# Two attention loops rolled so that value halves stand back to back, and self-attention's bank work split around them

## The chip, the core and the metric

The kernel runs on one core of one Trainium2 chip. The metric is device microseconds for one execution of the whole program. TensorE (PE) multiplies and writes to PSUM, eight banks of 128 x 512 fp32 numbers here; ScalarE (ACT) and VectorE (DVE) read PSUM; GpSimd (POOL) works on SBUF; SyncE (SP) issues the transfers. The engines run their own instruction lists and meet at semaphores.

## The reference

64 sequences of 64 tokens, 256 wide, float32, pass through two layers:

```python
x = x + xattn(layernorm(x), ctx)     # 16 heads of 128, keys and values from ctx (8 kv heads)
x = x + ffn(layernorm(x))            # rmsnorm, self-attention below, then 8 experts, top 2

q, k, v = h @ wq, h @ wk, h @ wv     # 16 query heads, 4 kv heads of 128
q, k = rmsnorm(q) * qnorm_w, rmsnorm(k) * knorm_w
q, k = rope(q), rope(k)              # the first 64 of 128 channels turned: rot*cos + rotate_half(rot)*sin
attn = softmax(where(causal, q @ k.T / sqrt(128), min))
x1 = x + (attn @ v) @ wo             # then x1 + sum over experts of combine * (silu(gate) * up) @ wd
```

Softmax, the norms and the products are all wanted in float32 accuracy.

## The kernel before

The 4096 rows are 32 tiles of 128 (two sequences each). Two tiles make a group of 256 rows, for which projections are made; a pass is four steps (t = 0 to 3, one tile each), and eight passes make a loop, of which the first and last are unrolled. Cross-attention runs to about 648 us of the span, self-attention from 668 to 1458, then the experts in eight chunks of 512 rows.

A product in float32 accuracy is three products of fp32r (`mm3`): high by high, high by low, low by high. So every result that is multiplied again is split: ScalarE copies it out of PSUM as the high part, VectorE subtracts and writes the low part. PSUM holds `b_score` (two banks), `b_pv` (two), `b_proj` (two), `b_out` and `b_misc`.

A step n on TensorE (`step`, L834) goes: transposes of the probabilities of tile n into `b_pv` (L756); the scores of tile n+1; projections for a later group, in `b_proj`, numbered "banks" j of which two are live at a time; value half 0 (`prob_v`, L761: probabilities times V for eight heads, into `b_pv`); half 1 of the out-product of tile n−1 (16 products for 8 heads); value half 1, into `b_pv` again once both readers have taken half 0 (`u_hi`, `u_lo`); half 0 of the out-product of tile n. "Even" and "odd" steps are those of t.

A group of self-attention has twelve banks: 0 and 1 keys, 2 to 9 queries, 10 and 11 the two tiles' V; ahead of bank 0 stands the Gram product of the norm's sum of squares (`project_gram`). Odd steps make the Gram product, the keys and four query banks, even steps the other four query banks and V. `bank_free` (L607) sets what a bank waits for: the readers of the bank two before it. Keys are read by VectorE (`read_keys`, L1525; its products are at L1532), queries and V by ScalarE. Banks 0, 2, 3, 6, 7 hold channels to be turned. For each, SyncE swaps halves by DMA into `mask_rot` (`swap`, L390), VectorE multiplies by the cosine (`turn`, L1509), GpSimd multiplies the swapped copy by the sine (L1792) and adds (`rotate`, L1784).

VectorE's other work: the low parts (L1310), maxima and shifts of scores, sums (`softmax_shift`, `softmax_sum`), `norm_group` and `scales` (root of the mean square by Newton steps at L241 to L246, for the next group's rows and the queries' and keys' factors), and the tail of a tile: two sums of out-product and residual (L1458, L1459) and, in cross-attention, a layer norm (L1469 to L1474). GpSimd divides the probabilities by their sums (`normalise`, L1776). Every engine's list is written by its own `step`, so the order of calls there is the order of work. No planner moves anything.

## Time and profile before

| | |
|---|---|
| median of 3 runs (lowest, highest) | 1767.64 us (1766.38, 1769.42) |
| the profiled execution | 1766.91 us, span 1765.1 us, granted clock 0.989 |
| TensorE, weight loads | busy 1696.6 us (96%), 1532.1 us (87%) |
| VectorE, ScalarE, GpSimd | 1271.7 us (72%), 791.1 us (45%), 645.0 us (37%) |

Busy shares say which engine is full, not where the time is lost. In the timelines a line is a run of like instructions of one engine, with its start, its busy time and, in brackets, the idle time ahead of it with what ended it. The spacing of starts tells more of TensorE than durations, as its products overlap.

### The profile page before, as it was taken

To read this page: it belongs to the slowest core of one execution; us is meant where nothing else is said; L and a number is where in the kernel's file an instruction comes from. 1 tells how busy PE (TensorE), PEld (TensorE's weight loads), DVE (VectorE), ACT (ScalarE), POOL (GpSimd) and SP (SyncE) were. 2 spreads that over 40 slices of the span, in tenths; PEclk is the share of its full clock that TensorE was granted. 3 is DMA by queue.
4 is the path that set the end of the run, shared out by engine and by line. 5 is a ranking of instruction groups with operands and counts; after the bars stand their busy time and mean duration, and the time that the engine had idled before them with its cause. 6 is when DMAs were issued, how large, how long until landed. Compare 5 with 4: busy or idle time off the path is not lost.

```text
span 1765.1 us, 35101 instructions
## 1 busy us (share of the span) xinstructions
PE 1696.6 (96%) x12005; PEld 1532.1 (87%) x12005; DVE 1271.7 (72%) x3002; ACT 791.1 (45%) x1636; POOL 645.0 (37%) x504
## 2 busy tenths in 40 slices
PE   6999999999999997899999999999999999999998
PEld 6898988988988877799999999999999987888887
DVE  4577777767777676677676777777677678877776
ACT  4444444444444443344444444444444454444443
POOL 0111111111111107554445554444455516656655
PEclk8999999999999998999999999999999999999999
DMA  5000100100100041111111111111111141121100
GB/s 173 3 28 28 43 27 27 39 27 27 42 27 31 26 161 31 43 48 40 49 44 40 48 48 37 43 46 39 45 48 48 33 132 34 37 69 40 36 13 24
DMA packets 102445, 80.37 MB, mean 46 GB/s; under 512 B 9696, under 2 KB 100964, under 8 KB 101860
## 3 DMA queue, kind: packets, MB, share of 16 engines
q1 hardware_dynamic: 102372, 79.42, 15.5%
q8 instruction: 43, 0.70, 0.2%
q14 instruction: 30, 0.25, 0.0%
HBM read 41.64 MB, written 16.78 MB: 33 GB/s over the span
## 4 chain that ended last, share of the span: by engine, by line
PE 85%; DVE 8%; issue 2%; ACT 2%; DMA 1%; POOL 1%; SPq 1%; DVEq 0%; POOLq 0%; ACTq 0%
PE b_proj L516 29%; PE b_out L516 22%; PE b_score L516 17%; PE b_pv L516 11%; PE b_pv L756 3%; PE b_misc L516 2%; ACT prob L1078 1%; PE b_misc L595 1%; DVE keys L1532 1%; DMA xin<-in_x_dram 1%; DVE qT L1718 1%; ACT k_sq L1044 1%; DVE k_sq L1694 0%; DVE weights L1658 0%; DVE summed L1458 0%
## 5 line engine op out<-in xcount | busy, mean ns | idle before, releaser
L516 PE MATMUL b_proj<-hT,weights 128*128 128x256 f32 x3456 | 435.3, 286 | 11.6 <-DVE keys L1532 11.5
L516 PEld LDWEIGHTS b_proj<-hT,weights 128*128 128x128 f32 x3456 | 422.8, 193 | 14.4 <-issue 14.1
L516 PE MATMUL b_out<-weights,U 128*128 128x512 f32 (+1 forms) x2048 | 396.3, 347 | 3.3 <-DVE summed L1459 3.3
L516 PEld LDWEIGHTS b_out<-weights,U 128*128 128x128 f32 x2048 | 314.8, 190 | 75.9 <-issue 16.3
L1781 POOL TENSOR_TENSOR prob<-prob,sm 128x512 f32<-128x512 f32 x128 | 143.2, 1139 | 560.2 <-DVE sm L1429 373.2
L516 PE MATMUL b_score<-keys,qT 128*128 128x64 f32 (+1 forms) x2048 | 237.7, 275 | 0.0
L516 PEld LDWEIGHTS b_score<-keys,qT 128*128 128x128 f32 x2048 | 234.2, 192 | 0.1
L1310 DVE TENSOR_TENSOR U<-b_pv,U 128x512 fp32r<-128x512 f32 x256 | 164.5, 684 | 93.5 <-ACT U L970 93.0
L970 ACT ACTIVATE U<-b_pv 128x512 fp32r<-128x512 f32 x256 | 139.9, 596 | 146.0 <-PE b_pv L516 145.1
L970 ACT ACTIVATE qT<-b_proj,norm_w 128x256 f32<-128x256 f32 x256 | 107.0, 470 | 134.6 <-PE b_proj L516 134.6
L516 PE MATMUL b_pv<-PT,V 64*128 64x256 f32 (+1 forms) x1152 | 154.7, 339 | 7.3 <-DVE U L1310 4.6
L970 ACT ACTIVATE PT<-b_pv 128x512 fp32r<-128x512 f32 x128 | 69.5, 595 | 193.2 <-PE b_pv L756 193.2
L516 PEld LDWEIGHTS b_pv<-PT,V 64*128 64x128 f32 x1152 | 110.3, 186 | 39.1 <-issue 26.2
L1310 DVE TENSOR_TENSOR PT<-b_pv,PT 128x512 fp32r<-128x512 f32 x128 | 82.3, 685 | 72.4 <-ACT PT L970 71.8
L1792 POOL TENSOR_TENSOR mask_rot<-mask_rot,sin_t 128x512 f32<-128x512 f32 x80 | 124.0, 1550 | 16.1 <-DMA mask_rot<-qT 12.3
L970 ACT ACTIVATE qT<-b_proj 128x256 f32<-128x256 f32 x258 | 85.4, 382 | 94.0 <-PE b_proj L516 90.7
L516 PEld LDWEIGHTS b_proj<-weights 128*128 128x128 f32 x768 | 99.5, 191 | 20.7 <-issue 10.4
L516 PE MATMUL b_proj<-weights 128*128 128x256 f32 x768 | 104.3, 286 | 10.0 <-DVE qT L1718 6.1
L1885 POOL TENSOR_TENSOR weights<-qT,weights 128x512 fp32r<-128x512 f32 x64 | 84.2, 1316 | 77.6 <-ACT weights L970 77.6
L1718 DVE SCALAR_TENSOR_TENSOR qT<-b_proj,cos_t,qT 128x256 f32<-128x256 f32 x256 | 105.9, 476 | 2.5 <-PE b_proj L516 1.9
L1424 DVE TENSOR_REDUCE sm<-prob 128x8 f32<-128x512 f32 x128 | 86.0, 681 | 26.6 <-ACT prob L1078 25.9
L1413 DVE TENSOR_REDUCE mx<-b_score 128x8 f32<-128x512 f32 x128 | 88.0, 687 | 14.4 <-PE b_score L516 11.7
(168 smaller groups left out, 2365.6 us busy)
## 6 DMA issues: line engine op xcount, KB each, us to landing
mask_rot<-qT SPq DMA_DIRECT2D x256, 64.0 KB, 2.0
xin<-in_x_dram SPq DMA_DIRECT2D x16, 256.0 KB, 2.8
res<-in_x_dram SPq DMA_DIRECT2D x16, 256.0 KB, 2.9
x_scratch<-summed SPq DMA_DIRECT2D x32, 128.0 KB, 1.9
y_scratch<-ln_out SPq DMA_DIRECT2D x32, 128.0 KB, 2.0
xin<-y_scratch SPq DMA_DIRECT2D x16, 256.0 KB, 2.7
res<-y_scratch SPq DMA_DIRECT2D x16, 256.0 KB, 2.8
mask_rot<-keys SPq DMA_DIRECT2D x64, 64.0 KB, 2.0
```

The costliest lines, as they stand in the source:

```text
L516: return nc.tensor.matmul(dst, lhsT, rhs, start=start, stop=stop, skip_group_check=True)
L595: last = nc.tensor.transpose(b_misc[:, c:c + P], xn[:, i, k * P:(k + 1) * P], eye_f[:])
L756: last = nc.tensor.transpose(b_pv[j // 4][:, j % 4 * P:(j % 4 + 1) * P], prob[:, j].rearrange("p b c -> p (b c)"), eye_f[:])
L970: return nc.scalar.activation(dst, src, ACT.Copy, scale=scale)
L1044: last = nc.scalar.activation(k_sq[:, j], src, ACT.Square, scale=2.0)
L1310: return tt(dst, src, high, ALU.subtract)
L1413: nc.vector.reduce_max(m, src, AX_X).then_inc(s["row_max"], 1)
L1424: last = nc.vector.reduce_sum(sm[:, t % 2, b, :], prob[:, :, b, :], AX_X)
L1718: nc.vector.scalar_tensor_tensor(out=total[:, u, tile, :], in0=b_proj[b][:, a * D:(a + 1) * D], scalar=comb[:, u, tile, e:e + 1], in1=tota ...
L1781: tt(p, p, sm[:, t % 2, b, :].unsqueeze(2).to_broadcast([P, NPAIR, S]), ALU.mult).then_inc(s["probs"], 1)
L1792: tt(wide, wide, by_batch(sin_t[:], KPAIR * 2 * GT), ALU.mult).then_inc(s["crossed"], 1)
L1885: tt(actT[:, slot, 1], act_f[:, slot], actT[:, slot, 0], ALU.subtract).then_inc(ex["a_lo"], 1)
```

## The change

The steps are written apart for the two loops (`cross_step`, `self_step`), and their order is new. On TensorE: transposes of probabilities; the first banks; value half 0 into `b_pv` and at once value half 1 into the two banks of `b_proj` (`value_bank`); the scores of n+1; the whole out-product of tile n (32 products), not one half of n−1 and one of n; then further banks. In cross-attention (2, 3) and (6, 7) stand ahead of the values, (4, 5) and (0, 1) behind the out-product. In self-attention the order of banks is `BANK_ORDER`: even steps 2, 3, 6, then 7, 10, 11; odd steps 4, 5, 8, 9, then the Gram product and keys of the next group. The bank two earlier in that order is what a bank waits for, so banks 4 and 5 wait for the low parts of V. Of the diff, the order, the banks and SyncE's swaps, now all in even steps:

```diff
-PLAIN_BANKS = (1, 4, 5, 8, 9, 10, 11)
+PLAIN_BANKS = (1, 10, 11, 4, 5, 8, 9)
+BANK_ORDER = (0, 1, 2, 3, 6, 7, 10, 11, 4, 5, 8, 9)
+EVEN_READY, EVEN_NEXT, ODD_READY = (2, 3, 6), (7, 10, 11), (4, 5, 8, 9)
...
+        def value_bank(ph, half, b, t, n):
+
+            if half == 0:
+                return b_pv[b]
+            if ph == SELF and type(n) is int and n == TILES - 1:
+                return b_score[b]
+            return b_proj[1 - b if ph == SELF and t % 2 else b]
...
         def proj_bank(ph, j):
 
-            return b_proj[(j + (1 if ph == SELF else 0)) % 2]
+            return b_proj[j % 2 if ph == CROSS else (BANK_ORDER.index(j) + 1) % 2]
...
-                    ahead = g + (2 if t % 2 else 1)
-                    if ph == SELF and is_there(ahead, GROUPS):
-                        slot = (t // GT + (2 if t % 2 else 1)) % 2
-                        for m in (range(3) if t % 2 else range(3, ROTS)):
-                            swap(ahead, it + (0 if t == 0 else 1), slot, m)
...
+                        if is_there(g + 1, GROUPS):
+                            for m in range(ROTS):
+                                swap(g + 1, it + t // GT, (t // GT + 1) % 2, m)
```

TensorE's waits and steps (first the cross step, then the self step):

```diff
+                    held = BANK_ORDER[at - 2]
+                    wait_read(pe, g, held)
+                    if held == 0:
                         pe.wait_ge(s["k_rot_ev"], ROTS * g + 1)
-                    elif j == KPAIR + 1:
+                    elif held == 1:
                         pe.wait_ge(s["k_pass_ev"], g + 1)
-                if ph == SELF and j == 0:
-                    need(pe, s["v_lo"], GT * g - 1)
+                    elif held >= KPAIR + NPAIR:
+                        pe.wait_ge(s["v_lo"], GT * g + held - KPAIR - NPAIR + 1)
...
+                    if half == 1 and is_there(ready, GROUPS):
+                        if ph == CROSS:
+                            pe.wait_ge(s["proj_ev"], PROJ[ph] * ready + (7 if t % 2 else 3) + b)
+                        else:
+                            wait_read(pe, ready, (ODD_READY if t % 2 else EVEN_READY)[b - 2])
+                    rows, to = slice(b * S, (b + 1) * S), value_bank(ph, half, b, t, n)
...
+            def cross_step(it, t):
+                ph, n = CROSS, it * STEPS + t
+                group_of[t] = it * 2 + t // GT
+                ready, next_ = ready_and_next(it, t)
...
+                if is_there(ready, GROUPS):
+                    for j in ((6, 7) if t % 2 else (2, 3)):
+                        project_pair(ph, ready, j)
+                prob_v(ph, n, t, 0)
+                prob_v(ph, n, t, 1, ready)
+                if t % 2 and is_there(next_, GROUPS):
+                    transpose_rows(ph, next_)
+                if is_there(n + 1, TILES):
+                    scores(ph, n + 1, it * 2 + (t + 1) // GT, (t + 1) % STEPS)
+                project_out(ph, n, 0)
+                project_out(ph, n, 1)
+                if is_there(next_, GROUPS):
+                    if t % 2:
+                        rows_are_there(ph, next_)
+                    for j in ((0, 1) if t % 2 else (4, 5)):
+                        project_pair(ph, next_, j)
+
...
+                if is_there(ready, GROUPS):
+                    if t % 2:
+                        spread_factors(ready)
+                    project_banks(ready, ODD_READY if t % 2 else EVEN_READY)
+                prob_v(ph, n, t, 0)
+                prob_v(ph, n, t, 1, ready)
+                if t % 2 == 0 and is_there(ready, GROUPS):
+                    square_sums(ready)
+                if t % 2 and is_there(next_, GROUPS):
+                    transpose_rows(ph, next_)
                 if is_there(n + 1, TILES):
-                    scores(ph, n + 1, gs + (t + 1) // GT, (t + 1) % STEPS)
-                if is_there(ahead, GROUPS):
-                    (first_work if t % 2 else second_work)(ph, ahead)
-                prob_v(ph, n, t, 0)
-                if ph == SELF and t % 2 == 0 and is_there(ahead, GROUPS):
-                    spread_factors(ahead)
-                if type(n) is not int or n > 0:
-                    project_out(ph, n - 1, 1)
-                prob_v(ph, n, t, 1)
+                    scores(ph, n + 1, it * 2 + (t + 1) // GT, (t + 1) % STEPS)
+                if is_first(n):
+                    pe.wait_ge(pr["hi_s"], 8)
+                    pe.wait_ge(pr["lo_wo"], WO_PIECES)
                 project_out(ph, n, 0)
                 if final:
                     pe.wait_ge(pr["rt_w"], 1)
                     router(0, 0)
-                if ph == SELF and t % 2 and is_there(ahead, GROUPS):
-                    square_sums(ahead)
...
+                project_out(ph, n, 1)
+                if is_there(next_, GROUPS):
+                    if t % 2:
+                        first_keys(next_)
+                    else:
+                        project_banks(next_, EVEN_NEXT)
```

VectorE's steps (cross, then self; the cross step ends with the tail of its own tile n), and GpSimd's part of the self step:

```diff
+            def cross_step(it, t):
+                ph, n = CROSS, it * STEPS + t
+                ready, next_ = ready_and_next(it, t)
                 probs_low(ph, n)
-                final = ph == SELF and type(n) is int
-                if final and n == TILES - 1:
+                u_low(ph, n, 0, t)
+                u_low(ph, n, 1, t)
+                if t % 2 and is_there(next_, GROUPS):
+                    rows_low(ph, next_)
+                if is_there(n + 1, TILES):
+                    softmax_shift(ph, n + 1, (t + 1) % STEPS)
+                    softmax_sum(ph, n + 1, (t + 1) % STEPS)
+                if t % 2 == 0 and is_there(ready + 1, GROUPS):
+                    norm_group(ready + 1, t // GT % 2, it + 2)
+                tail_norm(tail_sum(ph, n, t, it), t, it)
...
+                if there:
+                    if t % 2:
+                        turn(ready, gi, slot, range(4, ROTS))
+                        k_scale(ready, slot)
+                    else:
+                        turn(ready, gi, slot, range(2))
+                u_low(ph, n, 0, t)
+                u_low(ph, n, 1, t)
+                if t % 2 and is_there(next_, GROUPS):
+                    rows_low(ph, next_)
                 if more:
-                    softmax_shift(ph, n + 1, (t + 1) % STEPS)
-                gi = it + (0 if t == 0 else 1)
-                if ph == SELF and there and t % 2:
-                    h_times_gram(ahead)
+                    softmax_shift(ph, n + 1, t1)
+                if there and t % 2 == 0:
+                    turn(ready, gi, slot, range(2, 3))
+                if more:
+                    softmax_sum(ph, n + 1, t1)
+                if there and t % 2 == 0:
+                    turn(ready, gi, slot, range(3, 4))
+                    scales(ready + 1, 1 - slot, it + 2, is_there(ready + 1, GROUPS))
+                    v_low(ready, slot)
+                if not last:
+                    tail_sum(ph, n, t, it)
+                if t % 2 and is_there(next_, GROUPS):
+                    h_times_gram(next_)
                     for j in range(KPAIR):
-                        read_keys(ahead, slot, j)
-                if more:
-                    softmax_sum(ph, n + 1, (t + 1) % STEPS)
-                if ph == SELF and there:
-                    turn(ahead, gi, slot, range(1) if t % 2 else range(3, ROTS))
-                    if t % 2 == 0:
-                        v_low(ahead, slot)
-                if ph == CROSS and t % 2 == 0 and is_there(ahead + 1, GROUPS):
-                    norm_group(ahead + 1, 1 - slot, it + 2)
-                u_low(ph, n, 0)
-                before_ = (t - 1) % STEPS, it - (1 if t == 0 else 0)
-                ch = None
-                if ph == SELF and there and t % 2 == 0:
-                    k_scale(ahead, slot, (0,))
-                if type(n) is not int or n > 0:
-                    ch = tail_sum(ph, n - 1, *before_)
-                if ph == SELF and there:
-                    if t % 2:
-                        turn(ahead, gi, slot, range(1, 2))
-                    else:
-                        k_scale(ahead, slot, (1,))
-                u_low(ph, n, 1)
-                if final and n == TILES - GT - 1:
+                        read_keys(next_, 1 - slot, j)
...
+                if there:
+                    if t % 2:
+                        rotate(ready, gi, slot, range(4, ROTS))
+                    else:
+                        add_squares(ready)
+                        rotate(ready, gi, slot, range(3))
+                if is_there(n + 1, TILES):
+                    normalise(SELF, n + 1, (t + 1) % STEPS)
+                if there and t % 2 == 0:
+                    rotate(ready, gi, slot, range(3, 4))
```

ScalarE follows the same order; its copies of projections no longer stand between the two exponentials of a tile.

TensorE, one steady even step of self-attention with its border, before (line L756 begins the step):

```order
L516 MATMUL b_misc<-mean_f,k_sq 128x64 x8
L756 MATMUL b_pv<-eye_f,prob 128x128 x8
L516 MATMUL b_score<-keys,qT 128x2x64 x16
L516 MATMUL b_proj<-hT,weights 128x256 x48
L516 MATMUL b_proj<-weights,hT 128x512 x12
L516 MATMUL b_pv<-PT,V 128x256 x12
L516 MATMUL b_misc<-diag,mean_f 128x128 x2
L516 MATMUL b_out<-weights,U 128x512
...
L516 MATMUL b_pv<-PT,V 128x256 x12
L516 MATMUL b_out<-weights,U 128x512
```

and after (L754 begins it; the keys of the group come ahead of it):

```order
L527 MATMUL b_proj<-hT,gram 128x256 x9
L527 MATMUL b_proj<-hT,weights 128x256 x24
L754 MATMUL b_pv<-eye_f,prob 128x128 x8
L527 MATMUL b_proj<-hT,weights 128x256 x36
L527 MATMUL b_pv<-PT,V 128x256 x12
L527 MATMUL b_proj<-PT,V 128x256 x12
L527 MATMUL b_misc<-mean_f,k_sq 128x64 x8
L527 MATMUL b_score<-keys,qT 128x2x64 x16
L527 MATMUL b_out<-weights,U 128x512
...
L527 MATMUL b_proj<-hT,weights 128x256 x12
L527 MATMUL b_proj<-weights,hT 128x512 x12
```

The second value half (`b_proj<-PT,V`) has moved ahead of the scores and out-products, 36 of the 48 query products ahead of both halves, and the keys from behind the scores to behind the out-product, so that transposes lie between them and bank 2.

VectorE, the even step of self-attention, before: from the factors (`rs_v` to `xn`, eighteen rows) to V:

```order
L1382 TENSOR_SCALAR rs_v<-b_misc 128x6 [waits squares_ps_s]
L1346 BN_STATS stat<-xin 128x6 [waits x_in1_s]
...
L1399 TENSOR_SCALAR xn<-xin,rs_y 128x256 x2
L1413 TENSOR_REDUCE mx<-b_score 128x8 [waits score_ps_s]
...
L1424 TENSOR_REDUCE sm<-prob 128x8 [waits expd_s] x2
L1432 RECIPROCAL sm<-sm 128x16 [waits row_sum_s]
L1522 TENSOR_TENSOR qT<-qT,cos_t 128x4x128 [waits swap1_s]
L1522 TENSOR_TENSOR qT<-qT,cos_t 128x4x128 [waits swap0_s]
L1310 TENSOR_TENSOR V<-b_proj,V 128x512 [waits proj_ev_s] x2
```

and after, from the third turn:

```order
L1554 TENSOR_TENSOR qT<-qT,cos_t 128x4x128 [waits swap0_s]
L1456 TENSOR_REDUCE sm<-prob 128x8 [waits expd_s] x2
L1464 RECIPROCAL sm<-sm 128x16 [waits row_sum_s]
L1554 TENSOR_TENSOR qT<-qT,cos_t 128x4x128 [waits swap1_s]
L1414 TENSOR_SCALAR rs_v<-b_misc 128x6 [waits squares_ps_s]
L1378 BN_STATS stat<-xin 128x6 [waits x_in1_s]
...
L1431 TENSOR_SCALAR xn<-xin,rs_y 128x256 x2
L1342 TENSOR_TENSOR V<-b_proj,V 128x512 [waits proj_ev_s] x2
L1490 TENSOR_TENSOR summed<-b_out,res 128x256 [waits sum_st0_s,r_in1_s,out_ps_s]
L1491 TENSOR_TENSOR summed<-b_out,summed 128x256 [waits tail_s]
```

The factors have moved from the front of the step to behind the last turn, right ahead of V's low parts, and both stand behind two waits for swaps.

VectorE in an even step of cross-attention, before: sums, group norm, low parts of the value halves and the tail of tile n−1:

```order
L1368 TENSOR_SCALAR xn<-xin,stat,rs_y 128x256 [waits hT_ps_x,norm_rows_x]
L1368 TENSOR_SCALAR xn<-xin,stat,rs_y 128x256
L1310 TENSOR_TENSOR U<-b_pv,U 128x8x64 [waits u_hi_x] x2
L1458 TENSOR_TENSOR summed<-b_out,res 128x256 [waits r_in0_x,out_ps_x]
L1459 TENSOR_TENSOR summed<-b_out,summed 128x256 [waits tail_x]
L1310 TENSOR_TENSOR U<-b_pv,U 128x8x64 [waits u_hi_x,tail_x]
L1310 TENSOR_TENSOR U<-b_pv,U 128x8x64 [waits u_hi_x]
L1469 BN_STATS tstat<-summed 128x6
...
L1474 TENSOR_SCALAR ln_out<-summed,tstat,ts_y 128x256 [waits tail_x]
L1310 TENSOR_TENSOR PT<-b_pv,PT 128x512 [waits pT_hi_x] x2
```

and after, where PT is the low probabilities of the next tile:

```order
L1460 RECIPROCAL sm<-sm 128x16 [waits row_sum_x]
L1461 TENSOR_TENSOR sm<-sm,any_valid 128x16 [waits row_sum_x]
L1378 BN_STATS stat<-xin 128x6 [waits x_in1_x]
...
L1400 TENSOR_SCALAR xn<-xin,stat,rs_y 128x256 [waits hT_ps_x,norm_rows_x]
L1400 TENSOR_SCALAR xn<-xin,stat,rs_y 128x256
L1490 TENSOR_TENSOR summed<-b_out,res 128x256 [waits sum_st0_x,r_in1_x,out_ps_x]
L1491 TENSOR_TENSOR summed<-b_out,summed 128x256 [waits tail_x]
L1501 BN_STATS tstat<-summed 128x6 [waits tail_x]
...
L1506 TENSOR_SCALAR ln_out<-summed,tstat,ts_y 128x256 [waits ln_st0_x,tail_x]
L1342 TENSOR_TENSOR PT<-b_pv,PT 128x512 [waits pT_hi_x] x2
```

The low parts of values (U) have moved ahead of the maxima, and the tail, now that of tile n, stands unbroken between the group norm and the next tile's low probabilities.

## Rows read from the trace of the kernel before

**Rows 1.** page, section 4: the chain's shares by engine
```profile
PE 85%; DVE 8%; issue 2%; ACT 2%; DMA 1%; POOL 1%; SPq 1%; DVEq 0%; POOLq 0%; ACTq 0%
```

**Rows 2.** TensorE's waits, whole span: us in total, times, longest
```profile
PE b_proj L516 <- DVE keys L1532: 11.5, 15, 0.8
...
PE b_out L516 <- DVE summed L1459: 3.3, 16, 0.3
```

**Rows 3.** timeline of TensorE, a cross-attention step: start, us, instructions, [idle before]
```profile
150.00 0.97 PE L516 MATMUL b_pv<-PT,V 64*128 64x512 f32 x6
150.90 3.08 PE L516 MATMUL b_out<-weights,U 128*128 128x512 f32 x16
153.91 1.35 PE L516 MATMUL b_pv<-PT,V 64*128 64x512 f32 x6
155.19 3.10 PE L516 MATMUL b_out<-weights,U 128*128 128x512 f32 x16
```

**Rows 4.** timeline of TensorE, two self-attention steps
```profile
851.16 5.97 PE L516 MATMUL b_proj<-hT,weights 128*128 128x256 f32 x48 [0.77 <-DVE keys L1532]
857.06 1.32 PE L516 MATMUL b_pv<-PT,V 64*128 64x256 f32 x12
858.32 3.10 PE L516 MATMUL b_out<-weights,U 128*128 128x512 f32 x16
...
865.51 1.89 PE L516 MATMUL b_misc<-mean_f,k_sq 128*128 128x64 f32 x16
867.24 1.04 PE L756 MATMUL b_pv<-eye_f,prob 128*128 128x128 f32 x8
...
881.53 0.71 PE L516 MATMUL b_misc<-diag,mean_f 128*128 128x128 f32 x4
...
889.18 1.03 PE L756 MATMUL b_pv<-eye_f,prob 128*128 128x128 f32 x8
```

**Rows 5.** timeline of VectorE, a self-attention step
```profile
897.41 2.82 DVE L1532 TENSOR_TENSOR keys<-b_proj,norm_w 64x512 f32<-64x512 f32 x4 [0.51 <-ACT k_sq L1044]
...
902.84 2.14 DVE L1518 TENSOR_TENSOR keys<-keys,cos_t 64x512 f32<-64x512 f32 x2 [1.01 <-DMA mask_rot<-keys]
...
912.92 0.69 DVE L1522 TENSOR_TENSOR qT<-qT,cos_t 128x512 f32<-128x512 f32 x1 [0.86 <-DMA mask_rot<-qT]
...
917.48 0.15 DVE L1382 TENSOR_SCALAR rs_v<-b_misc 128x6 f32<-128x6 f32 x1
...
922.09 0.69 DVE L1413 TENSOR_REDUCE mx<-b_score 128x8 f32<-128x512 f32 x1
```

**Rows 6.** timeline of GpSimd, the same step
```profile
906.20 2.65 POOL L1798 TENSOR_TENSOR keys<-keys,mask_rot 64x512 f32<-64x512 f32 x2
```

**Rows 7.** timeline of VectorE, an even cross-attention step
```profile
144.30 0.69 DVE L1413 TENSOR_REDUCE mx<-b_score 128x8 f32<-128x512 f32 x1
...
147.00 0.69 DVE L1424 TENSOR_REDUCE sm<-prob 128x8 f32<-128x512 f32 x1 [0.69 <-ACT prob L1078]
...
148.22 0.75 DVE L1346 BATCH_NORM_STATS2 stat<-xin 128x6 f32<-128x256 f32 x2
...
149.56 0.89 DVE L241 TENSOR_SCALAR rs_y<-rs_v 128x2 int32<-128x2 int32 x1
...
152.25 0.73 DVE L1368 TENSOR_SCALAR xn<-xin,stat,rs_y 128x256 f32<-128x256 f32 x2
...
156.74 0.42 DVE L1469 BATCH_NORM_STATS2 tstat<-summed 128x6 f32<-128x256 f32 x1
...
160.12 1.28 DVE L1310 TENSOR_TENSOR PT<-b_pv,PT 128x512 fp32r<-128x512 f32 x2
```

**Rows 8.** timeline of GpSimd, the same cross-attention step
```profile
148.36 2.07 POOL L1781 TENSOR_TENSOR prob<-prob,sm 128x512 f32<-128x512 f32 x2 [6.04 <-DVE sm L1429]
```

**Rows 9.** timeline of VectorE, an expert's chunk
```profile
1545.79 1.23 DVE L243 TENSOR_TENSOR rs_t<-rs_y 128x4 f32<-128x4 f32 x1
```

**Rows 10.** page, section 5: ScalarE's reads of projections
```profile
L970 ACT ACTIVATE qT<-b_proj,norm_w 128x256 f32<-128x256 f32 x256 | 107.0, 470 | 134.6 <-PE b_proj L516 134.6
```

More of the change, by code:

```diff
@@ L488, in _ @@
                 swap(0, 0, 0, m)
-            for m in range(3):
-                swap(1, 0, 1, m)
             all_passes(SELF)
@@ L1165, in step @@
-                if ph == CROSS or not there:
-                    between = [lambda b=b: exps(ph, n + 1, t1, b) for b in range(2)] if more else []
-                    if there:
-                        work(ph, ahead, slot, t % 2 == 0, between)
-                    else:
-                        for f in between:
-                            f()
-                    u_high(ph, n, 0)
-                    seed_scores(ph, n + 2)
-                    u_high(ph, n, 1)
-                    if final and n == TILES - GT:
-                        chunk_scale(0, 0)
-                    return
@@ new lines, in self_step, with all_steps @@
+                if is_there(next_, GROUPS):
+                    if t % 2:
+                        read_gram(next_)
+                        read_banks(next_, next_slot, range(KPAIR))
+                    else:
+                        read_banks(next_, next_slot, EVEN_NEXT)
+            def all_steps(step):
+                for t in range(STEPS):
+                    step(0, t)
+                with act.Fori(1, PASSES - 1) as it:
+                    for t in range(STEPS):
+                        step(it, t)
+                for t in range(STEPS):
+                    step(PASSES - 1, t)
@@ L1566, in step, with self_step @@
+            def self_step(it, t):
+                ph, n = SELF, it * STEPS + t
+                ready, next_ = ready_and_next(it, t)
+                slot, gi, t1 = (t // GT + 1) % 2, it + t // GT, (t + 1) % STEPS
+                there, more = is_there(ready, GROUPS), is_there(n + 1, TILES)
+                last = type(n) is int and n == TILES - 1
+                probs_low(ph, n)
+                if last:
                     expert_lows(1)
                     router_weights()
-                if ph == SELF and there and t % 2 == 0:
-                    scales(ahead + 1, 1 - slot, it + 2, is_there(ahead + 1, GROUPS))
@@ L1601, in step @@
+                if t % 2 and is_there(next_, GROUPS):
+                    h_times_gram(next_)
+                    for j in range(KPAIR):
+                        read_keys(next_, 1 - slot, j)
+                if type(n) is int and n == TILES - GT - 1:
                     chunk_rms(chunk_statistics(0, 0, 1))
[L1602 removed]
+                if type(n) is int and n == TILES - GT:
                     expert_lows(0)
[L1604 to L1605 removed]
@@ L1632, in attention, with cross_attention @@
+            def cross_attention():
+                ph = CROSS
+                rows_low(ph, 0)
+                late_constants()
+                dve.wait_ge(pr["consts"], 2)
+                norm_group(1, 1, 1)
+                rows_low(ph, 1)
                 softmax_shift(ph, 0, 0)
                 softmax_sum(ph, 0, 0)
-                if ph == SELF:
-                    turn(1, 0, 1, range(3))
-                for t in range(STEPS):
-                    step(ph, 0, t)
-                with dve.Fori(1, PASSES - 1) as it:
-                    for t in range(STEPS):
-                        step(ph, it, t)
@@ L1871, in _ @@
             pool.wait_ge(pr["lo_wo"], WO_PIECES)
-            attention(SELF)
+            add_squares(0)
+            pool.wait_ge(att[SELF]["sq_added"], 2)
+            rotate(0, 0, 0, range(ROTS))
+            normalise(SELF, 0, 0)
+            all_steps(self_step)
             pool.wait_ge(pr["lo_e"], 4)
```

422 lines of the change are left out of this document (192 added, 230 removed).

## The prediction

> **What bounds the kernel now.** I read the busy shares first, then the chain that ended last, then what TensorE waits for, then one pair of steps of each loop in order of time. The chain lies on TensorE for 85% of the span [rows 1], which its busy share of 96% agrees with, so time is what TensorE issues, plus the places where its run is broken. The waits name two that recur: the keys of VectorE hold a bank of projections 15 times for 11.5 us, and `summed` holds an out-product 16 times for 3.3 us [rows 2]. The timelines name the rest, which no wait shows: every change from one kind of product to another costs about 0.2 us.
>
> In cross-attention a value half of 6 products takes 0.90 us from its start to that of the next product when it is undisturbed (150.00 to 150.90), and 1.28 us (153.91 to 155.19) when its second bank waits for VectorE's reading of the first half [rows 3]. 16 out-products take 3.0 us. In self-attention a half takes 1.26 us (857.06 to 858.32); the even step is 21.94 us (867.24 to 889.18); the keys stall shows as 0.77 of idle before the projections at 851.16 (0.86 against an unbroken run of starts) [rows 4].
>
> **Self-attention, steady part: 15 groups.**
> *Merged value halves.* Before, each half stands between other products; after, half 1 follows half 0 in other banks. Half 0's six products on the upper 64 rows and its six on the lower overlap in part: 12 products of 256 columns would take 1.44 us one after another at the 0.12 us spacing of 48 projections in 5.9 us (851.16 to 857.06), but the half takes 1.26 with its entry [rows 4]. Cross-attention shows the overlap cleaner: three pairs of 512 columns in 0.90, where six at 0.24 would be 1.44. I take the second half at six spacings, 0.74 us, in place of 1.26: 0.52 saved, and 0.20 for one entry fewer into the out-products. 0.72 a step, 1.44 a group.
> *Keys stall.* Bank 2 still waits until VectorE has read the first keys. Before, it follows the keys at once; after, the transposes of the probabilities (0.87 us) lie between. The stall of 0.86 goes; for what is left of it and of bank 3, which waits the same way, 0.1. Bound: 0 to 0.86 comes back.
> *Late V.* This is the new wait. Bank 4 of the odd step waits for VectorE's low part of V in bank 10, which stands at the end of a long chain. Let R be the end of the first two keys reads: two of the four that begin at 897.41, so 898.82. From there the transfer of the half-turned keys lands at 902.84, R+4.02; the turn takes 2.14, R+6.16; GpSimd adds in 2.65 (and starts 0.04 later), R+8.85; the next transfer lands 4.07 after that (908.85 to 912.92 before), R+12.9 [rows 5, 6]. Behind it VectorE has a turn of 0.69 and two sums as long as the maximum at 922.09, 0.69 each, R+15.0. The last swap depends on GpSimd's next product and add, 1.3 each as half of 2.65, so it starts at R+11.5 and lands at R+15.6; turn to R+16.3; the factors of the group after next take 4.6 (917.48 to 922.09), R+20.9; one low part 0.64 (two take 1.28 at 160.12) and its signal, R+21.7 [rows 5 to 7]. TensorE's wish: the even step takes over the square sums (865.51 to 867.24, 1.73) for the spread of factors (at 881.53, 0.71 listed and 0.47 to the next start) and loses one merging, 21.94 + 1.26 − 0.72 = 22.5 us from the end of the keys; R lies 0.8 behind that end, as the stall of before measures it, and transposes (0.87) and the spread (0.47) come ahead of bank 4: 22.5 − 0.8 + 1.34 = R+23.05 [rows 4]. So V is 1.3 early if nothing delays VectorE. But VectorE's small operations can be held by GpSimd: in cross-attention line 241 takes 0.89 us while GpSimd normalises from 148.36 to 150.43, and in the experts line 243 takes 1.23 [rows 7 to 9], where a small operation of the kind takes 0.15 undisturbed, as at 917.48 [rows 5]. Before, the factors ran with GpSimd idle; after, they run beside its normalise (2.07) and the fourth rotation. One to three such delays of 0.74 to 1.08 give R+22.4 to 24.9, so 0 to 1.9 late. I take 0.5, nearer to one or two than to three. The bound from the other side is every one of four GpSimd operations holding VectorE for 1.08 (1.23 less 0.15): 4.3, so R+26, 2.9 late.
> The Trainium skill, "SBUF — State Buffer", section "SBUF: two separate sides", says that VectorE and GpSimd share one port pair as an exclusive lock, held for a whole instruction, the loser fully blocked, for VectorE operations with two SBUF inputs. The trace agrees for line 243, a tensor-tensor, with 1.23 us, and shows it for line 241, with one input, too (0.89). By the rule each of the factors' four tensor-tensors could meet one of GpSimd's, and V would be the 2.9 us late of the bound just worked out.
> Sum for self-attention: 15 × (−1.44 − 0.86 + 0.1 + 0.5) = 15 × −1.7 = −25.5 us.
>
> **Cross-attention, steady part: 14 pairs of steps.** Gone are the waits of half 1 (0.38 in the even step) and of the out-products for `summed` (3.3 over 16, 0.2), and half 1 added behind half 0 is 0.36 cheaper (0.90 + 0.18 of border less 0.72), twice: −1.3 a pair. Against it: the sum and layer norm of tile n now stand on VectorE ahead of the low probabilities of n+1, and in even steps the norm of a group stands ahead of both. From the last score: maximum to the factor at 148.22 is 3.9 us (144.30 to 148.22), less 0.6 of idle for ScalarE's second exponential, which is no longer behind a projection's reading, 3.3; the group's norm 4.7 (148.22 to 152.98, with line 241 held as before); the sums 0.9; the layer norm 3.4 (156.74 to 160.20); low probabilities 1.28; signals 0.15: 13.75 us [rows 7]. TensorE meanwhile has the whole out-product (2 × 3.01 − 0.2), four banks (5.9) and transposes (0.87), less 0.2 of border: 12.4. So odd steps wait 1.35 for the probabilities. Bounds: 0 (the norm not held, ScalarE earlier) to 2.1 (ScalarE's 0.6 not gained). Sum 14 × (−1.3 + 1.35) = +0.7 us.
>
> **Second halves' banks.** Half 1 goes into banks of projections that must be read first; the last of them is written right before half 0. ScalarE reads a pair in two copies of 0.47 [rows 10], 1.1 us with its signal, and half 1's second part is wanted 1.1 to 1.3 behind. Just met: 0.05 for each of 62 steps, +3; bounds 0 to 0.5 each, as ScalarE is held by one copy of its own.
>
> **Ends.** The last two cross steps have no projections to hide the layer norm: 0.9 + 3.4 + 1.28 + 0.2 − 0.87 = 4.9 us each, about half of it lost before as well (there the norm of the tile before falls there): +5. The other edits (order of swaps on SyncE, the seeds, the weights' transfer for experts, the first group) move work that lies beside TensorE's; five swaps, one after another at 4.02, would still fit in a step of 22.5. 0, bounds −3 to +5.
>
> Sum: −25.5 + 0.7 + 3 + 5 = −16.8. The profiled execution, 1766.9 us (span 1765.1), stands 0.7 below the median of the runs. 1766.9 − 16.8 = 1750 us.
>
> **Rivals.**
> *GpSimd holds VectorE nowhere new.* V comes at R+21.7, in time (−7.5 us), and the group's norm loses its hold (0.74 of 1.35 in each of 14 pairs, −10). 1733 us; each alone about 1741. For it: before, all of the factors take 4.6, with nothing held [rows 5]. Against: GpSimd's last line of that step ends before them, and after it works beside them.
> *The halves gain nothing.* If half 1 cannot overlap the end of half 0 in self-attention and costs 1.26 again, twice 0.52 a group come back: 1750 + 15 × 1.04 = 1766 us, the same as before. For it: 1.26 is nearer to the unbroken 1.44 than to a full overlap. Against: the pairs at 150.00 run side by side [rows 3].
> The Trainium skill, "TensorE: Matmul & The Clock Gate", section "The mechanism" in Part 3, says that products start and end strictly in order. The 0.90 us for six products agrees only if two row halves run side by side; by the rule alone, in the program's order, six would take 1.44, and the time would be this rival's.
> *Slower: V is late by the whole chain.* One mechanism: the even step's chain keys, swap, turn, add, swap, turn, factors, low V is longer than the step, so that each group lasts as long as the chain. With the 2.9 us of the bound, 1750 + 15 × (2.9 − 0.5) = 1786 us. It is no gain from 0.5 + 16.8/15 = 1.6 us late, and over 0.2% slower from 1.9. For it: 13 of the 22 us are transfers and GpSimd's products and adds (4.0, 2.65, 2.6, 4.1), which nothing here shortens, and any delay in it is paid in full in each group. Against: 1.3 us of room.
> *The waits only move* (the change doesn't do what it says): half 1 waits for a bank of projections where it waited for its own, 0.25 us in each of 62 steps and not 0.05: +12.4, 1762 us.
>
> **How the numbers follow.** Forecast 0.42 (its own range 1740 to 1760), GpSimd holds nothing 0.17, the halves gain nothing 0.13, V late 0.20, waits move 0.08. 0.2% (3.5 us) is about what a measurement of this kernel can tell from no change. Faster: the forecast, the first rival and most of the waits: 0.66. Same: the second rival, 0.13. Slower: 0.20 and a tail of the waits, 0.21. The range leaves out about half of the first rival's and the third's outer parts: 1731 to 1784 us.
>
> **What would show it.** Right: no wait of a projection on the keys' reading; the group's period near 46.1 (47.77 before); two value halves in about 2.0 us; cross pairs still near 37.4 with one wait of about 1.3 on the low probabilities in odd steps; a wait of bank 4 on low V of about half a us, 15 times. Wrong: if bank 4's wait is over 1.6 us, if half 1's first product starts 0.3 or more behind its place, or if the out-products, undisturbed and 32 in a row, do not take 5.8 us.

## The result, and the profile after

The changed kernel takes 1824.05 us (median of 4 runs, 1821.45 to 1828.48) where the kernel before takes 1767.44 beside it: 1.032 times as long (95% interval 1.030 to 1.034). The forecast was 1750 us in a range of 1731 to 1784, so it missed in size and in sign.

The chain that ended last, from the page (shares of the span by engine), answers to [rows 1]; below it TensorE's longest waits over the whole span (line waited for: us in total, times, longest), which answer to [rows 2]:

```profile
PE 66%; DVE 14%; issue 6%; DMA 4%; SPq 4%; POOL 4%; ACT 1%; DVEq 0%; POOLq 0%; ACTq 0%
```

```profile
PE b_pv L527 <- issue: 36.1, 18, 5.6
PE b_proj L527 <- DVE V L1342: 22.7, 14, 5.9
PE b_misc L527 <- DVE q_factor L1428: 22.7, 15, 4.5
PE b_score L527 <- POOL qT L1843: 8.9, 1, 8.9
...
PE b_proj L527 <- DVE keys L1564: 0.5, 2, 0.3
```

TensorE's share of the chain has fallen from 85% to 66%. The keys' wait is gone, as forecast, but two others, for the factors (`q_factor`) and for V, come nearly once a group and cost over three times its 11.5 us. The largest, put down to issue, lies mostly in cross-attention (18.6 us of it in the steady steps) and is taken up in an experiment.

Where the 54.6 us between the two spans (1765.1 and 1819.7) lie, read from the starts of the probabilities' transposes, with which each step begins, and the last out-products of the two loops:

| stretch | before | after | difference | forecast |
|---|---|---|---|---|
| to the second cross step | 83.7 | 84.8 | +1.1 | 0 |
| cross, 28 steps | 523.4 | 520.8 | −2.6 | +0.7 |
| cross, the last steps | 41.3 | 53.5 | +12.2 | +5 |
| weights, first group of self | 69.0 | 75.9 | +6.9 | 0 |
| self, first two steps | 54.2 | 46.7 | −7.5 | 0 |
| self, 13 groups | 621.6 | 644.8 | +23.2 | −22.1 |
| self, the last steps | 65.0 | 83.7 | +18.7 | 0 |
| experts | 307.0 | 309.6 | +2.6 | 0 |

The forecast's other two groups of self-attention (−3.4), which lie among its first and last steps, and its +3 for the halves' banks stand in no row of the last column.

Two things were missed: the steady self-attention group, 49.60 us where 46.1 was forecast and 47.81 stood before, and the ends of both loops, +30.3 (the four rows of ends summed) where +5 was forecast. One steady group of self-attention, TensorE, answers to [rows 4] (start, us, instructions, idle before):

```profile
1131.97 1.03 PE L754 MATMUL b_pv<-eye_f,prob 128*128 128x128 f32 x8
...
1137.37 1.09 PE L527 MATMUL b_pv<-PT,V 64*128 64x256 f32 x10
1138.19 0.28 PE L527 MATMUL b_proj<-PT,V 64*128 64x256 f32 x1
...
1139.34 2.00 PE L527 MATMUL b_misc<-mean_f,k_sq 128*128 128x64 f32 x16
...
1144.72 5.89 PE L527 MATMUL b_out<-weights,U 128*128 128x512 f32 x32
1150.45 1.60 PE L527 MATMUL b_proj<-hT,weights 128*128 128x256 f32 x12
...
1154.64 1.03 PE L754 MATMUL b_pv<-eye_f,prob 128*128 128x128 f32 x8
1156.91 0.71 PE L527 MATMUL b_misc<-diag,mean_f 128*128 128x128 f32 x4 [1.23 <-DVE q_factor L1428]
1159.06 3.12 PE L527 MATMUL b_proj<-hT,weights 128*128 128x256 f32 x24 [1.44 <-DVE V L1342]
```

The even step is what was forecast: 22.67 us (22.5), two value halves in 1.97 (2.0), 32 out-products in 5.73 (5.8). Then TensorE stands still twice, 2.67 us together. VectorE and GpSimd in that stretch answer to [rows 5, 6]:

```profile
1149.09 0.99 DVE L1554 TENSOR_TENSOR qT<-qT,cos_t 128x512 f32<-128x512 f32 x1 [0.60 <-DMA mask_rot<-qT]
1150.01 0.15 DVE L1414 TENSOR_SCALAR rs_v<-b_misc 128x6 f32<-128x6 f32 x1
...
1151.20 0.80 DVE L1388 TENSOR_TENSOR rs_t<-stat 128x2 f32<-128x2 f32 x1
1152.04 1.22 DVE L1389 SCALAR_TENSOR_TENSOR rs_v<-rs_t,stat 128x2 f32<-128x2 f32 x1
...
1153.51 1.14 DVE L245 TENSOR_TENSOR rs_t<-rs_y 128x8 f32<-128x8 f32 x1
...
1156.76 1.64 DVE L1431 TENSOR_SCALAR xn<-xin,rs_y 128x256 f32<-128x256 f32 x2
1158.33 1.27 DVE L1342 TENSOR_TENSOR V<-b_proj,V 128x512 fp32r<-128x512 f32 x2
```

```profile
1149.49 2.50 POOL L1820 TENSOR_TENSOR prob<-prob,sm 128x512 f32<-128x512 f32 x2
1151.95 1.30 POOL L1831 TENSOR_TENSOR mask_rot<-mask_rot,sin_t 128x512 f32<-128x512 f32 x1
1153.33 1.30 POOL L1843 TENSOR_TENSOR qT<-qT,mask_rot 128x512 f32<-128x512 f32 x1
1156.99 1.26 POOL L1831 TENSOR_TENSOR mask_rot<-mask_rot,sin_t 128x512 f32<-128x512 f32 x1 [2.37 <-DMA mask_rot<-qT]
```

From 1150.01 to V at 1158.33 the factors take 8.3 us where they took 4.6 [rows 5]. Four lines last 0.6 to 1.1 us too long (0.80, 1.22 and 1.14 for what takes 0.16 or 0.17 elsewhere, and 1.64 for 0.61), and the first three end as one of GpSimd's instructions ends, at 1152.0, 1153.3 and 1154.6; at the fourth, which ends at 1158.40, GpSimd runs until 1158.25. Such a lengthening is called a hold below. Four are the prediction's worst case. TensorE's clock also pays. In two neighbouring groups, the stretch around the waits, by engine (us of the stretch; busy time of PE, PEld, DVE, ACT, POOL; granted clock; DMA share; GB/s):

```profile
1154.60:1163.00 8.40, 5.73 (x46) 5.26 (x45) 8.06 (x22) 3.19 (x7) 1.96 (x3) 1.00 0.21 55
...
1203.00:1212.00 9.00, 6.34 (x38) 5.82 (x37) 8.63 (x23) 2.42 (x5) 2.57 (x3) 0.81 0.21 48
```

After the same waits the clock stays at its upper level in one group and falls in the next (0.81 over 9 us, partly at the lower level). The odd step then lasts 25.9 or 27.4 us. Of the 45.5 us by which the 13 groups exceed their forecast, the longer waits make about 28 (13 × 2.17) and the clock 7.5 (five steps of 27.4 for 25.9); two early odd steps (28.1 and 29.6) and the even steps make most of the rest.

### The profile page after: what moved, and what is told of

Read it like the earlier page. It is cut to its first block, busy times and chain, and to the rows that moved or that the text cites. A ratio compares the mean times of both kernels' runs of the same rounds, so it can differ in the third digit from the quotient of the medians.

```text
span 1819.7 us, 34934 instructions
## 1 busy us (share of the span) xinstructions
PE 1682.4 (92%) x12005; PEld 1544.2 (85%) x12005; DVE 1339.2 (74%) x3002; ACT 788.9 (43%) x1636; POOL 639.1 (35%) x504
## 4 chain that ended last, share of the span: by engine, by line
PE 66%; DVE 14%; issue 6%; DMA 4%; SPq 4%; POOL 4%; ACT 1%; DVEq 0%; POOLq 0%; ACTq 0%
PE b_proj L527 25%; PE b_out L527 16%; PE b_score L527 15%; PE b_pv L527 7%; SPq L416 4%; DMA mask_rot<-qT 2%; POOL keys L1837 2%; PE b_pv L754 2%; DVE keys L1550 2%; DMA mask_rot<-keys 2%; DVE rs_t L245 1%; DVE xn L1431 1%; POOL qT L1843 1%; DVE rs_v L1389 1%; PE b_misc L606 1%
## 5 line engine op out<-in xcount | busy, mean ns | idle before, releaser
L527 PE MATMUL b_proj<-hT,weights 128*128 128x256 f32 x3456 | 456.2, 291 | 23.2 <-DVE V L1342 22.7
L527 PEld LDWEIGHTS b_proj<-hT,weights 128*128 128x128 f32 x3456 | 438.4, 198 | 30.1 <-DVE V L1342 17.0
L527 PE MATMUL b_out<-weights,U 128*128 128x512 f32 (+1 forms) x2048 | 378.8, 343 | 4.0 <-ACT U L1006 4.0
L1342 DVE TENSOR_TENSOR U<-b_pv,U 128x512 fp32r<-128x512 f32 x128 | 82.2, 683 | 118.9 <-ACT U L1006 118.9
L1114 ACT ACTIVATE prob<-prob,q_factor 128x512 f32<-128x512 f32 x64 | 46.4, 725 | 150.1 <-DVE prob L1447 150.1
L1843 POOL TENSOR_TENSOR qT<-qT,mask_rot 128x512 f32<-128x512 f32 x64 | 82.5, 1289 | 76.4 <-DVE qT L1554 72.8
L527 PE MATMUL b_pv<-PT,V 64*128 64x256 f32 (+1 forms) x576 | 75.6, 345 | 36.1 <-issue 36.1
L1940 POOL TENSOR_TENSOR qT<-qT,res 128x512 f32<-128x512 f32 x64 | 82.8, 1293 | 38.1 <-DVE qT L1771 38.1
L527 PEld LDWEIGHTS b_pv<-PT,V 64*128 64x128 f32 x576 | 54.0, 189 | 46.2 <-issue 39.4
L1771 DVE SCALAR_TENSOR_TENSOR qT<-qT,b_pv 128x512 f32<-128x512 f32 x64 | 43.9, 686 | 65.4 <-ACT res L1006 62.1
```

What stands on the lines that cost most here:

```text
L527: return nc.tensor.matmul(dst, lhsT, rhs, start=start, stop=stop, skip_group_check=True)
L1114: nc.scalar.activation(p, p, ACT.Exp, scale=scale).then_inc(s["expd"], 1)
L1342: return tt(dst, src, high, ALU.subtract)
L1843: last = tt(v, v, sines.rearrange("p (b h c) -> p b h c", h=2, c=S), ALU.add)
L1940: tt(act_f[:, e % 2], gated[:, e % 2], gate[:, e % 2], ALU.mult).then_inc(ex["act"], 1)
```

## The experiments

Theory A of the first two: VectorE, held by GpSimd, brings the factors and V late. (Each run's ratio is to the kernel before.) Its rival: the swaps' transfers set the group's length, or some other bank's reader does.

**GpSimd stopped beside the factors.**

```diff
                 if there and t % 2 == 0:
+                    pool.wait_ge(att[SELF]["factors"], ready + 1)
                     rotate(ready, gi, slot, range(3, 4))
```

> GpSimd's fourth rotation of a group waits until VectorE has written the queries' factors; everything else as in the changed kernel. Theory A (VectorE held): in the changed kernel the factors take 8.3 us in place of 4.6 because four small operations each last 0.8 to 1.2 us while GpSimd works, and TensorE waits 2.7 us a group for the factors and the low V. With GpSimd stopped only its normalise still overlaps: factors about 5.3 us, the wait near 0, the clock stays up, a group 46.3 to 46.8 in place of 49.6 us, 13 groups, about 1784 us. Theory B (transfers): the chain of swaps sets the time and the factors only look long; V stays late by 2 us or more, or the scores of the odd step wait for the delayed rotation instead: 1815 to 1835 us.

Measured: 1774.94 us, 1.005 (1.0034 to 1.0065), 49 under the changed kernel; a group 46.22. VectorE's factors in one group, with only GpSimd's normalise (1118.15 to 1120.64) beside them:

```profile
1119.86 0.80 DVE L1388 TENSOR_TENSOR rs_t<-stat 128x2 f32<-128x2 f32 x1
1120.69 0.16 DVE L1389 SCALAR_TENSOR_TENSOR rs_v<-rs_t,stat 128x2 f32<-128x2 f32 x1
...
1121.10 0.17 DVE L245 TENSOR_TENSOR rs_t<-rs_y 128x8 f32<-128x8 f32 x1
...
1123.37 0.61 DVE L1431 TENSOR_SCALAR xn<-xin,rs_y 128x256 f32<-128x256 f32 x2
```

To the end of the last row, the same instructions in the same order take 5.32 us (in every other group 6.35, with a hold at L1431) in place of 8.39, the median of the changed kernel. The only thing taken away is GpSimd beside them, the swaps are issued as before, and the time is 9 us better than even A's 1784. So the holds are shown. With the clock that follows their waits they turn the gain of self-attention into a loss: the 13 groups take 600.9 us here, 644.8 in the changed kernel and 621.6 in the kernel before.

**The fourth turn behind V.**

```diff
-                    turn(ready, gi, slot, range(3, 4))
                     scales(ready + 1, 1 - slot, it + 2, is_there(ready + 1, GROUPS))
                     v_low(ready, slot)
+                    turn(ready, gi, slot, range(3, 4))
```

> VectorE's fourth turn stands behind the factors and the low V in place of ahead of them. Theory A (place in VectorE's list): the factors start 1.6 us earlier, GpSimd has no add beside them, one to two holds are left, low V comes about 3 to 4 us earlier: no wait for V, a group about 46.3, 1780 us. Theory B (something else on TensorE makes the odd step long, as a bank's reader): the wait turns up at another bank and a group stays at 48.5 or more, over 1810 us.

Measured: 1769.91 us, 1.0015 (1.000 to 1.003), 54 under the changed kernel; a group 46.10, the clock 1.00 from 800 to 1400 us. VectorE's factors, then what is left of TensorE's wait:

```profile
1122.36 0.86 DVE L1388 TENSOR_TENSOR rs_t<-stat 128x2 f32<-128x2 f32 x1
1123.25 0.97 DVE L1389 SCALAR_TENSOR_TENSOR rs_v<-rs_t,stat 128x2 f32<-128x2 f32 x1
1124.25 1.23 DVE L243 TENSOR_SCALAR rs_y<-rs_v 128x8 int32<-128x8 int32 x1
```

```profile
1129.07 6.01 PE L527 MATMUL b_proj<-hT,weights 128*128 128x256 f32 x48 [0.28 <-DVE V L1342]
```

Three holds are left (7.34 us to the end of the last row), one more than A said, but the factors follow the reciprocal at once, 1.5 us earlier, as they no longer wait for the last swap and its turn, and one hold goes. That is enough. With a wait for V of 0.3 (0.5 in the forecast) the 13 groups average the forecast's 46.1, the later ones 45.9: the other terms of its sum, taken together, were right to 0.2 us.

**Cross-attention's layer norm later.** Even tiles' norms go behind the next tile's low probabilities, and so does that of tile 29:

```diff
                 probs_low(ph, n)
+                for pending in put_off:
+                    tail_norm(*pending)
+                put_off.clear()
                 u_low(ph, n, 0, t)
...
-                tail_norm(tail_sum(ph, n, t, it), t, it)
+                put_off.append((tail_sum(ph, n, t, it), t, it))
+                if t % 2 and not (type(n) is int and n == TILES - GT - 1):
+                    tail_norm(*put_off.pop())
```

> Cross-attention alone: the layer norm of an even tile (and of the tile before the last two) goes behind the next tile's low probabilities. Theory A: the wait of 1.33 us in each odd step goes (14 x 1.33 = 18.6 us), and of the last two steps' waits of 4.5 and 4.7 us with their slow clock some 10 to 12 us come back: about 1794 us. Theory B (VectorE is full): low parts of the values or the maxima become late, TensorE waits there, and no more than the last steps' 10 us come back: about 1812 us.

Measured: 1795.59 us, 1.016 (1.013 to 1.019), 28.5 under the changed kernel. TensorE in an odd step of the changed kernel, ahead of its value halves, and the last but one step there:

```profile
159.69 3.11 PE L527 MATMUL b_proj<-hT,weights 128*128 128x256 f32 x24
164.13 0.97 PE L527 MATMUL b_pv<-PT,V 64*128 64x512 f32 x6 [1.33 <-issue]
```

```profile
626.04 1.65 PE L527 MATMUL b_pv<-PT,V 64*128 64x512 f32 x6 [4.54 <-issue]
627.46 1.52 PE L527 MATMUL b_proj<-PT,V 64*128 64x512 f32 x6
628.90 7.09 PE L527 MATMUL b_score<-keys,qT 128*128 128x64 f32 x32
635.75 7.11 PE L527 MATMUL b_out<-weights,U 128*128 128x512 f32 x32
```

and the same two places with the norm later:

```profile
156.91 3.11 PE L527 MATMUL b_proj<-hT,weights 128*128 128x256 f32 x24
159.94 0.97 PE L527 MATMUL b_pv<-PT,V 64*128 64x512 f32 x6
```

```profile
619.47 1.65 PE L527 MATMUL b_pv<-PT,V 64*128 64x512 f32 x6 [1.69 <-ACT PT L1006]
623.86 5.79 PE L527 MATMUL b_out<-weights,U 128*128 128x512 f32 x32 [1.46 <-ACT U L1006]
```

As A said, the 28 steady steps get shorter by 18.4 us in all (14 × 1.32) and the last ones by 10.8. The wait at 164.13, which the list puts down to issue, was thus for the low probabilities behind the layer norm. In the last steps TensorE's waits fall only from 9.9 to 6.1 us in sum. The rest goes with the clock: after 4.54 us of standing still the scores took 7.09 us and the out-products 7.11, at a granted clock of 0.71 (the stretch's row, same columns as above), and now the out-products take 5.79:

```profile
626.00:648.00 22.00, 17.69 (x84) 15.68 (x84) 11.55 (x30) 4.52 (x8) 2.05 (x2) 0.71 0.41 127
```

**The two ends of self-attention.**

```diff
                 v_low(0, 0)
+                turn(0, 0, 0, range(2, 4))
                 k_scale(0, 0)
-                turn(0, 0, 0, range(2, ROTS))
+                turn(0, 0, 0, range(4, ROTS))
...
+                if type(n) is int and n == TILES - GT:
+                    chunk_rms(chunk_statistics(0, 0, 1))
```

> Only the two ends of self-attention: the first group's third and fourth turn ahead of the key scaling; at the end, the first chunk's root mean square behind the low probabilities of tile 30, the experts' low parts ahead of that tile's sum, ScalarE's copy of the chunk's rows behind the last value halves. Theory A: waits of 8.9 (first scores), 5.6, 2.8 and 3.3 us are of VectorE's and ScalarE's order and most go: 14 to 20 us, about 1807 us. Theory B: the ends are bound by the chain of one tile (scores, softmax, values), and another wait takes their place: under 6 us, 1818 us or more.

Measured: 1805.29 us, 1.021 (1.018 to 1.024), 18.8 under the changed kernel, in A's range. The first group gains 9.9 us, as A said. The end as a whole gains nothing (84.0 us against 83.7): of TensorE's waits in the changed kernel

```profile
1475.67 1.79 PE L527 MATMUL b_pv<-PT,V 64*128 64x256 f32 x10 [5.63 <-issue]
...
1494.32 1.06 PE L527 MATMUL b_pv<-PT,V 64*128 64x256 f32 x10 [2.79 <-issue]
```

both go, and others come:

```profile
1478.44 1.97 PE L754 MATMUL b_pv<-eye_f,prob 128*128 128x128 f32 x8 [3.62 <-POOL prob L1821]
...
1487.90 5.46 PE L527 MATMUL b_out<-weights,U 128*128 128x512 f32 x16 [3.05 <-issue]
```

Yet the step before tile 30's takes 24.0 us for 20.0, with a wait for the factors (3.6 for 1.0) that lies ahead of what the edit moves. It takes 24.3 with the layer norm later, too, an edit that leaves self-attention as it was. From tile 30's step on the end takes 37.3 us for 41.1, so what was moved gains 3.8. The two traces lie 12.1 us apart, the medians 18.8; where the other 6.7 went, no trace shows.

**All repairs, and another order at the end.** The fourth turn, the layer norm and the first group as above; the chunk's root mean square in tile 29's step, the router's product behind the out-product.

```diff
                 project_out(ph, n, 0)
+                project_out(ph, n, 1)
                 if final:
                     pe.wait_ge(pr["rt_w"], 1)
                     router(0, 0)
-                project_out(ph, n, 1)
```

> The changed kernel with the three repairs together: fourth turn behind the low V, even tiles' layer norm later in cross-attention, the first group's turns ahead of its key scaling; and a second try at the end of self-attention (the chunk's root mean square in the gap of tile 29's step, the experts' second low parts and the router's weights behind tile 31's value parts, the router's product behind the whole out-product). Theory A (the losses are separate): 1824 less 54, 28.5, 10 and at the end 8 to 12, 1720 to 1724 us, faster than before by 2.5%. Theory B (one repair lays bare a wait that another had covered): 1735 to 1750 us.

Measured: 1738.02 us, 0.984 (0.982 to 0.986). The time is in B's range. Yet the three repairs add up stage by stage (28 cross steps 502.4, first group 66.2, 13 groups 599.0, each within 0.3 of its own run), but for cross-attention's last steps (44.3 for 42.7). It is mainly the end that falls short of A: 5.2 us less in self-attention, but 7.0 more in the experts. Of these, 1.8 are the router's product itself, which now stands behind the border of the two stages, and 1.3 a wait for VectorE's routing after it; the rest was not placed. And the root mean square met data that had not landed, which held the value parts behind it on VectorE (one line), and TensorE's out-product behind those (the other):

```profile
1376.04 1.41 DVE L1378 BATCH_NORM_STATS2 stat<-keys 128x6 f32<-128x256 f32 x4 [5.29 <-DMA keys<-y_scratch]
```

```profile
1381.72 8.55 PE L527 MATMUL b_out<-weights,U 128*128 128x512 f32 x32 [5.83 <-issue]
```

**The wait of GpSimd on top.** The line of the first experiment, added to the kernel of all repairs.

> As the kernel of all repairs, and GpSimd's fourth rotation also waits for the factors. Theory A (holds): with the turn already late only the rotation's product stands beside the factors; one hold of 1.06 us goes, low V comes 1 us earlier and the last 0.3 us of wait for V in each group goes: 3 to 4 us faster than that kernel. Theory B: the rotation's delay reaches the next group's scores or the swap behind it and costs as much: no change or slower.

Measured: 1732.97 us, 0.981 (0.978 to 0.983); 5.1 under the kernel of all repairs; a group 45.77 in place of 46.08, 13 groups 4.0 us less. That is A's size, but not quite A's way: the hold at L243 goes, in every other group one comes at L1431 (1.38 us), and only in the groups without it does the wait for V go (8 such waits in the span in place of 14; odd steps of 22.7 and 23.2 us in turn). In the last run below, whose steady steps are the same, nearly every group has that hold, so the 4.0 us are not a fixed gain.

**Value halves taken apart.** In odd steps of self-attention:

```diff
                 prob_v(ph, n, t, 0)
-                prob_v(ph, n, t, 1, ready)
+                split = t % 2 and is_there(next_, GROUPS)
+                if not split:
+                    prob_v(ph, n, t, 1, ready)
...
                     scores(ph, n + 1, it * 2 + (t + 1) // GT, (t + 1) % STEPS)
+                if split:
+                    prob_v(ph, n, t, 1, ready)
```

ScalarE and VectorE read that half in the same new place.

> As the kernel of all repairs, but in the odd steps of self-attention (15 of them) value half 1 stands behind the rows' transposes and the scores, no longer right behind half 0. Theory A (the merging is worth what the prediction set): a half by itself costs 0.52 us more and 0.2 for one border: 15 x 0.5 to 0.7 = 8 to 11 us slower than that kernel. Theory B (halves gain nothing from standing together): within 2 us of it. If VectorE's maxima, later by the low part, decided, it would show as a wait on the probabilities: over 20 us slower.

Measured: 1749.26 us, 11.2 over the kernel of all repairs, at the top of A's range, with the wait for V as it was; a steady odd step 24.09 in place of 23.24. TensorE:

```profile
1102.73 1.32 PE L527 MATMUL b_pv<-PT,V 64*128 64x256 f32 x12
1103.99 0.65 PE L606 MATMUL b_misc<-eye_f,xn 128*128 128x128 f32 x4
...
1108.14 1.32 PE L527 MATMUL b_proj<-PT,V 64*128 64x256 f32 x12
1109.40 5.92 PE L527 MATMUL b_out<-weights,U 128*128 128x512 f32 x32
```

Each half takes 1.26 by itself, 2.52 together against 1.97 side by side; with the borders 0.85 a step, where the prediction had 0.72.

**A third order at the end.** The router's weights in tile 29's step, the root mean square behind its sums, both experts' low parts behind tile 30's sums, the router's product between the halves again.

> All repairs with GpSimd's wait for the factors, and a third order at the end of self-attention: the router's weights in the gap of tile 29's step, the chunk's root mean square behind that step's sums, both experts' low parts behind tile 30's sums, the router's product again between the two halves of the out-product. Theory A (the waits at the end, 5.6, 2.8 and 3.3 us, are of VectorE's and ScalarE's order, and the earlier tries put the work where its data had not come or where the experts waited for it): 8 to 10 us under the kernel with all repairs and the GpSimd wait, 1723 to 1726 us. Theory B (the end is bound by one tile's chain): within 3 us of it, 1730 to 1736 us.

Measured: 1729.26 us, 0.979 (0.978 to 0.981): 2.1% under the kernel before and some 95 us under the changed one. Self-attention's last steps and the experts together take 387.8 us, 6.8 less than in the kernel with the GpSimd wait, which is nearer to A. But the 13 groups take 2.7 more (597.8 for 595.0), so the whole is 3.7 us less, nearer to B's range: the theories stay undecided. Three waits remain there (3.3, 1.7 and 2.3 us), the second for GpSimd's normalise. Whether the rest, 11.7 us over the kernel before in the last steps alone (76.7 against 65.0), is more than work that now comes later, was not separated.

## Why the prediction was wrong

*Right.* The merging (1.44 us a group): 1.97 and 5.73 us where 2.0 and 5.8 were set, and 0.85 a step when undone. The keys' stall: gone. The even step: 22.67 for 22.5. Cross-attention: its new wait 1.33 for 1.35, its pairs −2.6 us in all for +0.7. The waits of second halves for their banks, +3, don't show: half 1's products start 0.8 us behind half 0's in both loops.

*The step that failed first: late V, taken at 0.5 us, measured at 2.67.* The chain was named link by link, and its first links came as set (the keys' turn 4.0 us after R). Wrong was the choice of how often GpSimd holds VectorE: the prediction took one to two holds where its own bound had four, and four is what came, 3.7 us (8.3 for 4.6). The rest is smaller: the add took 2.94 for 2.65, and the last turn began at R+16.3 for R+15.6 and took 0.99. Also, the spread of factors waits first, and needs only the factors; the prediction looked at bank 4 alone.

*The step that was left out: the clock.* Waits of 2.7 us cost 1.5 more in about every other group, and behind the first of the two waits at the end of cross-attention the granted clock was 0.71 over 22 us. No term of the sum held that.

*The ends, taken at +5, measured at +30.3.* In cross-attention the two waits were sized right (4.9; 4.54 and 4.66), but half of them was set down as lost before already, where [rows 3] show only the steady state; the kernel before waited 2.6 us in all there. Self-attention's ends were put at nothing (−3 to +5 with all the other edits), as work that lies beside TensorE's, and came to +18.1 (6.9 − 7.5 + 18.7). At the first group it was VectorE's order, as moving two turns gave back 9.9; at the last steps the cause stays in part open.

*The rivals.* The slower one, V late by the whole chain, is what happened, at 2.67 of the 2.9 us that it named; given 0.20, it was priced at 1786 us, as it lacked the clock and the ends. That GpSimd holds VectorE nowhere new is refuted by the four holds, that the halves gain nothing by taking them apart, and that the waits only move by the 0.8 us between halves. Its mechanism was cited in the prediction: the Trainium skill, "SBUF — State Buffer", section "SBUF: two separate sides", has VectorE and GpSimd locked out of a shared port pair for a whole instruction. The trace agrees, as three of the four holds shown end with GpSimd's instructions. The rule names VectorE's operations in a two-port mode and those with two SBUF inputs; L243 (1.23 us) and L1431 have one tensor input and were held too, and which mode they run in no run here shows.

## What to carry to other kernels

When an edit moves a string of short operations of one engine, look at what the other engine on the same memory does beside its new place, and price each of those operations as one full hold; a string that is nearly on time is then late by the sum. Size a wait with the clock that follows it, and look at the first and the last turns of a loop as stretches of their own: here they cost more than the steady state. A change with a sound gain and one bad neighbour is worth taking apart: one line moved gave back 54 us.

## What the runs showed of the hardware

Products of different row halves don't keep the program's order: in the changed kernel half 1's first product starts at 1138.19, ahead of the last two of half 0 (one of them at 1138.30), though it stands behind them in the list of work. The Trainium skill, "TensorE: Matmul & The Clock Gate", section "The mechanism" in Part 3, says that starts and ends are strictly in order; across row halves this trace shows otherwise, and the measurement decides. (Starts in the list's order would make six products of 512 columns last five spacings of 0.24 us, about 1.20, as the fourth can run beside the third, and not the 1.44 that the prediction set beside that rule; measured is 0.90.) A scalar-tensor-tensor was held as well (L1389, 1.22 us for 0.16), not only the plain tensor-tensor.
